# Two conditional attention layers: the next batch's statistics one pass earlier, its transposes ahead of a product

## The chip, the cores and the metric

The kernel runs on one core of one Trainium2 chip. The time is the device time of one execution in microseconds (us), the median of several runs. The engines are TensorE (PE), VectorE (DVE), ScalarE (ACT), GpSimd (POOL) and the queue of SyncE (SP), which issues the transfers. Each runs its own list of instructions in order and waits on semaphores for the others.

## The reference

Four batches of 512 tokens with 256 features go through two layers, each of which normalises its input, attends, normalises again, scales and shifts by a condition, and projects. The change is in layer 0:

```python
b, t, d = x.shape                      # 4, 512, 256
h = num_head                           # 8
dh = d // h                            # 32
xn = _ln(x, ln_w, ln_b)
q = xn @ Wq + bq
k = xn @ Wk + bk + (1.0 - src_mask) * -1000000.0
q = jax.nn.softmax(q.reshape(b, t, h, dh), axis=-1)
k = jax.nn.softmax(k.reshape(b, t, h, dh), axis=1)
v = ((xn @ Wv + bv) * src_mask).reshape(b, t, h, dh)
att = jnp.einsum('bnhd,bnhl->bhdl', k, v)
y = jnp.einsum('bnhd,bhdl->bnhl', q, att).reshape(b, t, d)
emb_out = (jax.nn.silu(emb) @ W_emb + b_emb)[:, None, :]
scale, shift = jnp.split(emb_out, 2, axis=2)
hh = _ln(y, ln2_w, ln2_b) * (1.0 + scale) + shift
hh = jax.nn.silu(hh) @ W_out + b_out
return x + hh
```

Layer 1 has 16 heads of 16 features and softmax attention over 512x512 scores for each head.

## The kernel before

The tokens of a batch are four tiles of 128 on the partitions (`NT` = 4), the features two tiles of 128 (`KT` = 2). Each engine's order is written out by hand, once for each engine, with semaphores between them. A semaphore that is counted by batch is a `Signal`; a `Chain` makes an engine wait for its own instruction before the next.

Layer 0 is a pipeline of two stages. Stage A of a batch takes the statistics of x (`norm_stats`: four BN_STATS, a copy into `spare`, four BN_AGGR into `mean_var`), lets POOL make `rstd` from the variance (`norm`), normalises (`norm_apply`, four tiles of `xn_in`), transposes on PE (`a_turn`), makes keys (`a_keys`) and queries with values (`a_qv`), and the exponentials of both. Stage B transposes the exponentials (`b_turn`), multiplies keys by values (`b_attention`, the product of 256 features by 512 tokens that is called the key-value product here; DVE scales it into `att`), multiplies the queries by `att` (`b_output`), normalises the result y (`xn_mid`, `b_turn_xn`), and goes through tanh (ACT), silu (DVE, `tanh_h`) and the output product (`b_project`), which DVE adds to x (`residual`).

`layer0` runs `stage_a(0)`, with the rest of the setup in it, then `both(b)` for b = 0 and 1 in a loop, then `both(2, early=True)`, in which layer 1 begins as well. These three are called pass 0, pass 1 and pass 2. Pass b does stage B of batch b and stage A of batch b+1, interleaved. In the profile pass 0 begins on PE at 42.9 us, pass 1 at 68.5 us, pass 2 at 92.9 us.

In DVE's order a pass begins with `new.stats()` of batch b+1, then `old.attention()` (copy of `film_now`, reciprocal `k_rec`, and, when PE's product is there, the two instructions that write `att`), then the four tiles of `xn_in`, then `old.sums()` (`q_sum`, `q_rec`), the mask, and `old.output()` (y, its statistics), `new.keys`, `xn_mid` and so on, with `old.residual()` last. On PE a pass begins with 16 transposes (`b_turn`), the key-value product, and 8 transposes of `xn_in` (`a_turn`).

Of the kernel before, what the change touches and what calls it, by code (L numbers as in the profile page):

```python
# [60 lines left out]
def build(nc, a, out):  # L61
    with ExitStack() as ctx:
# [52 lines left out]
        stats = [sb(f"stats{i}", [P, NT, 6]) for i in range(2)]  # L115
# [323 lines left out]
        def _(pool):  # L439
# [27 lines left out]
            def norm(i, b):  # L467

                m = i % 2
                pool.wait_ge(stats_ready[i].sem, stats_ready[i].at(b, 1))  # L470
                nc.gpsimd.tensor_tensor(var_eps[m][:, :], mean_var[m][:, :, 1], eps_col[:, :], ALU.add).then_inc(pool_norm[i].sem, 1)  # L471
                pool.wait_ge(pool_norm[i].sem, pool_norm[i].at(b, 1))
                nc.gpsimd.tensor_tensor(rstd[m][:, :], var_eps[m][:, :], minus_half[:, :], ALU.pow).then_inc(rstd_ready[i].sem, 1)  # L473
# [8 lines left out]
            def split(b, f):  # L482

                pool.wait_ge(part0_ready.sem, part0_ready.at(b, f + 1))
                nc.gpsimd.tensor_tensor(qk_rest[:, f, :, :], qk[:, f, :, :], qk_part[:, 0, f, :, :], ALU.subtract  # L485
                                        ).then_inc(rest_ready.sem, 1)
                pool.wait_ge(part1_ready.sem, part1_ready.at(b, f + 1))
                nc.gpsimd.tensor_tensor(qk_part[:, 2, f, :, :], qk_rest[:, f, :, :], qk_part[:, 1, f, :, :], ALU.subtract  # L488
                                        ).then_inc(part2_ready.sem, 1)

            def stage_a(b):
                norm(0, b)
                pool.wait_ge(loaded["vectors"], 16)
                plus_bias(0, b)
                pool.wait_ge(plus_ready[0].sem, plus_ready[0].at(b, 1))
                clear()
                pool.wait_ge(loaded["x_rest"], 16)

            def both(b, early=False):
                norm(0, b + 1)  # L500
                plus_bias(0, b + 1)
                if early:
                    norm(2, 0)
                norm(1, b)
                if early:
                    split(0, 0)

            layer0(pool, stage_a, both)

# [231 lines left out]
        def _(dve):  # L741
# [70 lines left out]
            def norm_stats(i, b, src, step):  # L812

                for n in range(NT):
                    last = token_stats(i, src, n)
                step(last)
                mean_and_variance(i, b)
# [10 lines left out]
            def norm_apply(i, b, src):  # L828
                for n in range(NT):
                    norm_tile(i, b, src, n)  # L830
# [17 lines left out]
                return nc.vector.tensor_copy(dst, by_batch[:, first:first + count, bass.ds(b, 1)].rearrange("p a b -> p (a b)"))  # L848


            class StageA:
                def __init__(self, b):
                    self.b, self.step = b, Chain(dve, dve_a, b)

                def stats(self):
                    norm_stats(0, self.b, tokens_of(self.b), self.step)

                def mask(self):

# [66 lines left out]
            def stage_a(b):  # L926
                weights0()
                st = StageA(b)
                dve.wait_ge(loaded["x_first"], 16)
                st.stats()  # L930
                norm_apply(0, b, tokens_of(b))
                biases0()
                st.mask()
                for f in range(KT):
                    if f == KT - 1:
                        dve.wait_ge(loaded["masks"], 2 * 16)
                    st.keys(f)
                for j in range(2):
                    st.take_qv(2 * j)
                    st.take_qv(2 * j + 1)  # L940
                    st.centre(j)
                rest_of_setup()
                dve.wait_ge(loaded["x_rest"], 16)

            def both(b, early=False):
                new, old = StageA(b + 1), StageB(b, 4, 6)
                new.stats()
                old.attention()
                norm_apply(0, b + 1, tokens_of(b + 1))
                old.sums()  # L950
                new.mask()
                if early:
                    norm_stats(2, 0, tokens_of(0), Chain(dve, dve_pre, 0))
                old.output()
                new.keys(0)
                new.keys(1)
                if early:
                    norm_apply(2, 0, tokens_of(0))
                norm_apply(1, b, y)
                new.take_qv(0)  # L960
                new.take_qv(1)
                new.centre(0)
                old.silu()
                new.take_qv(2)
                new.take_qv(3)
                new.centre(1)
                old.residual()

            layer0(dve, stage_a, both)
# [138 lines left out]
        def _(pe):  # L1108
# [122 lines left out]
            def b_turn(b, bank, q_bank):  # L1231
                pe.wait_ge(k_exp_ready.sem, k_exp_ready.at(b, KT))

                pe.wait_ge(q_exp_ready.sem, q_exp_ready.at(b, 1))
                for n in range(NT):
                    for f in range(KT):
                        c = (n % 2) * D + f * P
                        last = nc.tensor.transpose(ps[:, bank + n // 2, c:c + P], k_exp[:, f, n * P:(n + 1) * P], ident)
                last.then_inc(k_tok_ps.sem, 1)
                pe.wait_ge(q_exp_ready.sem, q_exp_ready.at(b, 2))  # L1240
                for n in range(NT):
                    for f in range(KT):
                        last = nc.tensor.transpose(ps[:, q_bank + f, n * P:(n + 1) * P], q_exp[:, n, f * P:(f + 1) * P], ident)
                last.then_inc(q_t_ps.sem, 1)
# [34 lines left out]

            def both(b, early=False):  # L1280
                b_turn(b, 4, 2)
                b_attention(b, 4)
                a_turn(b + 1)
                b_output(b, 6)

                a_keys(b + 1)
                a_qv(b + 1, (0, 1))
                if early:
                    keep_warm(WARM_EARLY, EARLY_BANK)

                    turn_xn(2, 0, 0, EARLY_BANK)
                b_turn_xn(b, (4, 6) if early else (4, 5))
                if early:
                    pe.wait_ge(xnt_ready[1].sem, xnt_ready[1].at(0, 1))
                    turn_xn(2, 0, 1, EARLY_BANK)
                a_qv(b + 1, (2,))
                if early:
                    pe.wait_ge(xnt_ready[1].sem, xnt_ready[1].at(0, 2))
                    qk_half(0, EARLY_BANK, 0)
                    qk_half(0, EARLY_BANK, 1)  # L1300
                a_qv(b + 1, (3,))
                if early:
                    pe.wait_ge(qk_ready.sem, qk_ready.at(0, 1))
                    qk_half(1, EARLY_BANK, 0)
                    qk_half(1, EARLY_BANK, 1)
                b_project(b, 6)
# [238 lines left out]
```

## Time and profile before

| | us |
|---|---|
| median of 3 runs | 445.7 |
| lowest, highest run | 445.46, 449.43 |
| span of the profiled execution | 445.0 |
| PE busy in it | 401.5 |
| DVE busy in it | 330.9 |
| ACT busy in it | 243.0 |
| POOL busy in it | 89.8 |
| mean granted TensorE clock | 0.973 |

The span runs from the first to the last instruction of the profiled execution. Its own time as a run isn't listed apart from the three; the lowest of these lies 0.5 us above the span, the median 0.7 us. Layer 0 with the setup takes about the first 125 us of the span, layer 1 the rest. Times below are from the start of the span. In the timelines a row is a merged group of instructions, and a product of 32-bit operands has two records for each instruction, a transpose has one.

### The profile page before, as it was taken

To read this page: it belongs to the slowest core of one execution; us is meant where nothing else is said; L and a number is where in the kernel's file an instruction comes from. 1 tells how busy PE (TensorE), PEld (TensorE's weight loads), DVE (VectorE), ACT (ScalarE), POOL (GpSimd) and SP (SyncE) were. 2 spreads that over 40 slices of the span, in tenths; PEclk is the share of its full clock that TensorE was granted. 3 is DMA by queue.
4 is the path that set the end of the run, shared out by engine and by line. 5 is a ranking of instruction groups with operands and counts; after the bars stand their busy time and mean duration, and the time that the engine had idled before them with its cause. 6 is when DMAs were issued, how large, how long until landed. Compare 5 with 4: busy or idle time off the path is not lost.

```text
span 445.0 us, 6566 instructions
## 1 busy us (share of the span) xinstructions
PE 401.5 (90%) x1971; PEld 184.4 (41%) x1971; DVE 330.9 (74%) x709; ACT 243.0 (55%) x432; POOL 89.8 (20%) x82
## 2 busy tenths in 40 slices
PE   8198998989985899999988999998999998989986
PEld 4045647474473523433522334542343542233334
DVE  4955897989746798676778877788887777888223
ACT  1014253431543116777665787666788657667742
POOL 2950313113035101043101125101024300000000
PEclk9789899999997999999998999999999999999999
DMA  8910000000056401036611026632024552000101
GB/s 244 380 66 2 0 25 0 24 1 1 1 177 178 145 24 50 2 119 192 193 46 28 1 74 184 195 100 74 1 71 135 179 162 73 1 1 1 49 0 47
DMA packets 25768, 36.08 MB, mean 81 GB/s; under 512 B 2120, under 2 KB 21000, under 8 KB 25744
## 3 DMA queue, kind: packets, MB, share of 16 engines
q1 hardware_dynamic: 25744, 35.79, 25.7%
q8 instruction: 12, 0.20, 0.2%
q14 instruction: 12, 0.10, 0.1%
HBM read 20.96 MB, written 14.69 MB: 80 GB/s over the span
## 4 chain that ended last, share of the span: by engine, by line
PE 62%; DVE 20%; issue 7%; ACT 6%; POOL 3%; DMA 1%; SPq 0%; DVEq 0%; ACTq 0%; POOLq 0%
PE ps L1381 12%; PE ps L1205 12%; PE ps L1365 9%; PE ps L1336 9%; DVE row_max L990 8%; PE ps L1191 4%; PE ps L1199 3%; DVE stats L802 2%; PE ps L1176 2%; PE ps L1251 2%; ACT probs L658 2%; POOL rstd L473 2%; PE ps L1395 1%; DVE xn_in L825 1%; DVE xn_mid L825 1%
## 5 line engine op out<-in xcount | busy, mean ns | idle before, releaser
L990 DVE TENSOR_REDUCE row_max<-ps 128x1 f32<-128x512 f32 x256 | 167.5, 686 | 45.0 <-PE ps L1336 44.2
L658 ACT ACTIVATE probs<-ps 128x512 f32<-128x512 f32 x256 | 142.3, 595 | 64.0 <-PE ps L1365 63.3
L1336 PE MATMUL ps<-k_stack,q_stack 99*128 99x512 bf16 x256 | 98.5, 385 | 7.5 <-DVE row_max L990 5.7
L1365 PE MATMUL ps<-q_stack,k_stack 101*128 101x512 bf16 x256 | 96.5, 383 | 5.0 <-ACT probs L658 5.0
L1381 PE MATMUL ps<-probs,v 128*32 128x512 f32 x512 | 70.9, 612 | 0.0
L1365 PEld LDWEIGHTS ps<-q_stack,k_stack 101*128 101x128 bf16 x256 | 24.5, 97 | 66.2 <-ACT probs L658 36.2
L1336 PEld LDWEIGHTS ps<-k_stack,q_stack 99*128 99x128 bf16 x256 | 25.0, 98 | 55.7 <-DVE row_max L990 38.3
L471 POOL TENSOR_TENSOR var_eps<-mean_var,eps_col 128x4 f32<-128x4 f32 x15 | 3.0, 199 | 193.3 <-DVE mean_var L809 193.3
L1205 PE MATMUL ps<-w_out,tanh_h 128*128 128x256 f32 x128 | 30.6, 380 | 0.2
L1114 PE MATMUL ps<-zeros 128*128 128x512 bf16 x87 | 27.7, 416 | 1.2 <-DVE zeros L749 1.2
L1205 PE MATMUL ps<-w_qv,xn_t 128*128 128x512 f32 x64 | 28.8, 592 | 0.0
L485 POOL TENSOR_TENSOR qk_rest<-qk,qk_part 128x1024 f32<-128x1024 f32 x8 | 17.1, 2136 | 57.0 <-ACT qk_part L571 57.0
L1205 PEld LDWEIGHTS ps<-w_out,tanh_h 128*128 128x128 f32 x128 | 24.1, 190 | 6.7 <-DVE tanh_h L835 1.8
L582 ACT ACTIVATE probs<-probs,k_negmax 128x512 f32<-128x512 f32 x8 | 5.8, 722 | 37.9 <-DVE k_negmax L868 37.9
L1199 PE MATMUL ps<-xn_t,w_k 128*128 128x512 f32 x32 | 16.9, 678 | 9.5 <-DVE w_qv L766 9.5
L488 POOL TENSOR_TENSOR qk_part<-qk_rest,qk_part 128x1024 bf16<-128x1024 f32 x8 | 17.0, 2128 | 41.4 <-ACT qk_part L575 41.4
L1381 PEld LDWEIGHTS ps<-probs,v 128*32 128x32 f32 x512 | 11.2, 108 | 22.5 <-issue 18.4
L547 ACT COPY xn_t<-ps 128x512 f32<-128x512 f32 x16 | 8.9, 581 | 21.1 <-PE ps L1176 20.6
L563 ACT ACTIVATE qk<-ps,bias_col 128x512 f32<-128x512 f32 x16 | 11.0, 687 | 16.8 <-PE ps L1191 16.8
L479 POOL TENSOR_TENSOR x<-x,vec 128x1024 f32<-128x1024 f32 (+1 forms) x8 | 18.9, 2363 | 0.0
L1205 PE MATMUL ps<-w_v,xn_t 128*128 128x256 f32 x64 | 17.5, 397 | 0.8 <-ACT qk L563 0.8
L666 ACT COPY max_row<-ps 8x512 bf16<-8x512 bf16 x16 | 8.9, 559 | 16.4 <-PE ps L1349 16.4
(135 smaller groups left out, 519.0 us busy)
## 6 DMA issues: line engine op xcount, KB each, us to landing
scratch<-qk_part SPq DMA_DIRECT2D x16, 384.0 KB, 3.2
q_stack<-scratch SPq DMA_DIRECT2D x16, 384.0 KB
k_stack<-scratch SPq DMA_DIRECT2D x16, 384.0 KB
scratch<-qk_part SPq DMA_DIRECT2D x16, 256.0 KB, 2.5
scratch<-qk_part SPq DMA_DIRECT2D x16, 128.0 KB, 1.8
x<-in_x SPq DMA_DIRECT2D x1, 1536.0 KB, 13.6
out<-x SPq DMA_DIRECT2D x3, 512.0 KB, 3.2
mask_wide<-in_mask_BxSx_fk SPq DMA_DIRECT2D x4, 256.0 KB, 3.2
```

The costliest lines, as they stand in the source:

```text
L479: nc.gpsimd.tensor_tensor(tokens_of(b), tokens_of(b), bias_out[:, layer:layer + 1, :].to_broadcast([P, NT, D]), ALU.add).then_inc(plus_rea ...
L485: nc.gpsimd.tensor_tensor(qk_rest[:, f, :, :], qk[:, f, :, :], qk_part[:, 0, f, :, :], ALU.subtract).then_inc(rest_ready.sem, 1)
L488: nc.gpsimd.tensor_tensor(qk_part[:, 2, f, :, :], qk_rest[:, f, :, :], qk_part[:, 1, f, :, :], ALU.subtract).then_inc(part2_ready.sem, 1)
L658: nc.scalar.activation(probs[:, s % PROBS, hh, :], ps[:, SCORES + u % 3, :], ACT.Exp).then_inc(probs_ready.sem, 1)
L990: nc.vector.tensor_reduce(row_max[:, g, n, m:m + 1], ps[:, MAXIMA + i % 2, :], AX.X, ALU.max).then_inc(a_read.sem, 1)
L1114: mm(ps[:, bank, :], zeros[:, 0:P], zeros[:, :], start=True, stop=True)
L1191: last = mm(ps[:, bank, :], wt[:, half, o * P:(o + 1) * P], xn_t[1][:, half, :], start=(half == 0), stop=(half == KT - 1))
L1199: last = mm(ps[:, bank, :], wt[:, f, o * P:(o + 1) * P], xn_t[0][:, f, :], start=(f == 0), stop=(f == KT - 1))
L1205: last = mm(out_cols, left[:, f, n * P:(n + 1) * P], wt[:, f, 0:width], start=(f == 0), stop=(f == KT - 1))
L1336: mm(ps[:, MAXIMA + i % 2, :], q_stack[0:K_MAX, h, n * P:(n + 1) * P], k_stack[0:K_MAX, h, :], start=True, stop=True).then_inc(a_ps.sem, 1)
L1365: mm(ps[:, SCORES + u % 3, :], k_stack[0:K_EXP, g * HG + hh, m * P:(m + 1) * P], q_stack[0:K_EXP, g * HG + hh, :], start=True, stop=True). ...
L1381: last = mm(ps[32 * hh:32 * hh + 32, OUTPUT, :], v1[:, m, g * HG + hh, :], probs[:, s % PROBS, hh, :], start=(m == 0), stop=(m == NT - 1))
```

## The change

On DVE the statistics of x leave the head of a pass. `stats_in(b + 1)` stands at the end of `stage_a`, so before the loop, and `stats_in(b + 2)` stands in passes 0 and 1 between the last `centre` of stage A and `residual` of stage B. The pass now begins with `norm_apply` of `xn_in`, and `old.attention()` comes behind it. On POOL `norm(0, ...)` moves with the statistics, to the end of `stage_a` and of passes 0 and 1. On PE `a_turn(b + 1)` changes places with `b_attention(b, 4)`. Nothing is added or left out; `self.step.k = 1` keeps the count of the `Chain`, whose first step `stats_in` now takes.

```diff
--- before.py
+++ after.py
@@ -495,15 +495,17 @@
                 pool.wait_ge(plus_ready[0].sem, plus_ready[0].at(b, 1))
                 clear()
                 pool.wait_ge(loaded["x_rest"], 16)
+                norm(0, b + 1)
 
             def both(b, early=False):
-                norm(0, b + 1)
                 plus_bias(0, b + 1)
                 if early:
                     norm(2, 0)
                 norm(1, b)
                 if early:
                     split(0, 0)
+                else:
+                    norm(0, b + 2)
 
             layer0(pool, stage_a, both)
 
@@ -848,12 +850,15 @@
                 return nc.vector.tensor_copy(dst, by_batch[:, first:first + count, bass.ds(b, 1)].rearrange("p a b -> p (a b)"))
 
 
+            def stats_in(b):
+
+                norm_stats(0, b, tokens_of(b), Chain(dve, dve_a, b))
+
+
             class StageA:
                 def __init__(self, b):
                     self.b, self.step = b, Chain(dve, dve_a, b)
-
-                def stats(self):
-                    norm_stats(0, self.b, tokens_of(self.b), self.step)
+                    self.step.k = 1
 
                 def mask(self):
 
@@ -927,7 +932,7 @@
                 weights0()
                 st = StageA(b)
                 dve.wait_ge(loaded["x_first"], 16)
-                st.stats()
+                stats_in(b)
                 norm_apply(0, b, tokens_of(b))
                 biases0()
                 st.mask()
@@ -941,12 +946,12 @@
                     st.centre(j)
                 rest_of_setup()
                 dve.wait_ge(loaded["x_rest"], 16)
+                stats_in(b + 1)
 
             def both(b, early=False):
                 new, old = StageA(b + 1), StageB(b, 4, 6)
-                new.stats()
+                norm_apply(0, b + 1, tokens_of(b + 1))
                 old.attention()
-                norm_apply(0, b + 1, tokens_of(b + 1))
                 old.sums()
                 new.mask()
                 if early:
@@ -964,6 +969,8 @@
                 new.take_qv(2)
                 new.take_qv(3)
                 new.centre(1)
+                if not early:
+                    stats_in(b + 2)
                 old.residual()
 
             layer0(dve, stage_a, both)
@@ -1279,8 +1286,8 @@
 
             def both(b, early=False):
                 b_turn(b, 4, 2)
+                a_turn(b + 1)
                 b_attention(b, 4)
-                a_turn(b + 1)
                 b_output(b, 6)
 
                 a_keys(b + 1)
```

DVE, start of pass 2 (`stats` here of x, `mean_var` its mean and variance; passes 0 and 1 have the same order with register instructions between), before:

```order
L802 BN_STATS stats<-x 128x6 x4
L807 COPY spare<-stats 128x1
L809 BN_AGGR mean_var<-stats 128x2 x4
L848 COPY film_now<-by_batch 128x4
L897 RECIPROCAL k_rec<-k_sum 128x2
L901 SCALAR_TENSOR_TENSOR att<-ps,k_rec,consts 128x128 x2
L825 TENSOR_SCALAR xn_in<-x,mean_var,rstd 128x256 x4
L907 TENSOR_REDUCE q_sum<-probs 128x32
L908 RECIPROCAL q_rec<-q_sum 128x32
L861 TENSOR_SCALAR mask_wide<-mask_wide 128x512
```

The same engine after the change, from the last instruction of the moved statistics in pass 1 through the two halves of the residual (`x<-ps,x`) and the loop's branch to `att` of pass 2:

```order
L811 BN_AGGR mean_var<-stats 128x2 x4
L844 REGISTER_ALU
L846 ISA
L846 TENSOR_TENSOR x<-ps,x 128x512
L846 ISA
L846 TENSOR_TENSOR x<-ps,x 128x512
L288 REGISTER_ALU
L288 COMPARE_AND_BRANCH
L827 TENSOR_SCALAR xn_in<-x,mean_var,rstd 128x256 x4
L850 COPY film_now<-by_batch 128x4
L902 RECIPROCAL k_rec<-k_sum 128x2
L906 SCALAR_TENSOR_TENSOR att<-ps,k_rec,consts 128x128 x2
```

The statistics stand ahead of the residual of the pass before, `xn_in` is first in the pass, and `att` and `q_sum` come behind `xn_in` directly.

PE, start of pass 2 (`ps<-consts,...` are transposes; `k_tok` is the transposed exponential of the keys, L1251 the key-value product), before:

```order
L1238 MATMUL ps<-consts,probs 128x128 x8
L1243 MATMUL ps<-consts,probs 128x128 x8
L1251 MATMUL ps<-probs,k_tok 128x128 x8
L1176 MATMUL ps<-consts,xn_in 128x128 x8
L1261 MATMUL ps<-att,q_t 128x128 x8
L1199 MATMUL ps<-xn_t,w_k 128x512 x4
```

and after:

```order
L1245 MATMUL ps<-consts,probs 128x128 x8
L1250 MATMUL ps<-consts,probs 128x128 x8
L1183 MATMUL ps<-consts,xn_in 128x128 x8
L1258 MATMUL ps<-probs,k_tok 128x128 x8
L1268 MATMUL ps<-att,q_t 128x128 x8
L1206 MATMUL ps<-xn_t,w_k 128x512 x4
```

The eight transposes of `xn_in` stand ahead of the key-value product, and the product of queries and `att` follows that product directly.

## Rows read from the trace of the kernel before

**Rows 1.** Page, busy time of each engine, and the chain that ended last by engine

```profile
PE 401.5 (90%) x1971; PEld 184.4 (41%) x1971; DVE 330.9 (74%) x709; ACT 243.0 (55%) x432; POOL 89.8 (20%) x82
...
PE 62%; DVE 20%; issue 7%; ACT 6%; POOL 3%; DMA 1%; SPq 0%; DVEq 0%; ACTq 0%; POOLq 0%
```

**Rows 2.** Waits in layer 0: who waited for whom, total us, times, longest

```profile
PE ps L1176 <- DVE xn_in L825: 3.9, 4, 1.1
```

**Rows 3.** Timeline of PE, pass 1: start us, length us, line, what [idle before, releaser]

```profile
68.48 1.04 PE L1238 MATMUL ps<-consts,probs 128*128 128x128 f32 x8
69.35 1.04 PE L1243 MATMUL ps<-consts,probs 128*128 128x128 f32 x8
70.70 2.05 PE L1251 MATMUL ps<-probs,k_tok 128*128 128x128 f32 x16 [0.31 <-ACT k_tok L597]
73.85 1.73 PE L1176 MATMUL ps<-consts,xn_in 128*128 128x128 f32 x8 [1.10 <-DVE xn_in L825]
75.42 1.95 PE L1261 MATMUL ps<-att,q_t 128*128 128x128 f32 x16
...
89.39 3.72 PE L1205 MATMUL ps<-w_out,tanh_h 128*128 128x256 f32 x16
```

**Rows 4.** Timeline of DVE, pass 1, from the end of pass 0

```profile
67.50 0.69 DVE L844 TENSOR_TENSOR x<-ps,x 128x512 f32 x1
...
69.40 1.39 DVE L802 BATCH_NORM_STATS2 stats<-x 128x6 f32 x4
...
70.90 0.37 DVE L809 BATCH_NORM_AGGREGATE mean_var<-stats 128x2 f32<-128x6 f32 x4
...
72.86 0.61 DVE L901 SCALAR_TENSOR_TENSOR att<-ps,k_rec,consts 128x128 f32<-128x128 f32 x2 [1.47 <-PE ps L1251]
73.39 1.37 DVE L825 TENSOR_SCALAR xn_in<-x,mean_var,rstd 128x256 f32 x4
74.67 1.22 DVE L907 TENSOR_REDUCE q_sum<-probs 128x32 f32<-128x1024 f32 x1
...
77.67 1.23 DVE L912 TENSOR_TENSOR y<-ps,q_rec 128x1024 f32<-128x1024 f32 x1
...
83.66 1.38 DVE L825 TENSOR_SCALAR xn_mid<-y,mean_var,rstd 128x256 f32<-128x256 f32 x4
...
88.04 1.29 DVE L835 SCALAR_TENSOR_TENSOR tanh_h<-tanh_h,half_h 128x512 f32<-128x512 f32 x2 [0.28 <-ACT tanh_h L558]
```

**Rows 5.** Timeline of POOL, pass 1

```profile
71.62 1.01 POOL L473 TENSOR_TENSOR rstd<-var_eps,minus_half 128x4 f32<-128x4 f32 x1
```

**Rows 6.** Timeline of all engines, start of pass 0

```profile
45.00 1.40 DVE L802 BATCH_NORM_STATS2 stats<-x 128x6 f32 x4 [0.26 <-DVE by_batch L796]
...
45.58 2.70 PE L1251 MATMUL ps<-probs,k_tok 128*128 128x128 f32 x16
...
47.23 1.03 POOL L473 TENSOR_TENSOR rstd<-var_eps,minus_half 128x4 f32<-128x4 f32 x1
...
50.22 1.21 DVE L907 TENSOR_REDUCE q_sum<-probs 128x32 f32<-128x1024 f32 x1
```

**Rows 7.** Timeline of all engines, pass 2

```profile
92.94 1.04 PE L1238 MATMUL ps<-consts,probs 128*128 128x128 f32 x8
...
99.07 1.21 DVE L907 TENSOR_REDUCE q_sum<-probs 128x32 f32<-128x1024 f32 x1
...
109.82 1.38 DVE L825 TENSOR_SCALAR xn_in<-x,mean_var,rstd 128x256 f32<-128x256 f32 x4
```

**Rows 8.** Stretches of 1 us: length, PE busy (instructions), granted clock, DMA share, GB/s

```profile
42.00:43.00 1.00, 0.12 (x1) 1.00 0.00 0
...
44.00:45.00 1.00, 1.00 (x7) 0.50 0.00 0
...
47.00:48.00 1.00, 1.00 (x10) 0.93 0.00 0
...
139.00:140.00 1.00, 0.39 (x1) 0.65 1.03 337
```

## The prediction

> **What bounds the kernel now.** I read the page first, for which engine is on the chain that ended last: PE is busy 90% of the span and makes 62% of the chain, DVE 20% [rows 1]. Then the waits of the three layer-0 passes, to see what stops PE there: it waits 3.9 us in four waits for the first tile of `xn_in`, 1.1 us at the longest [rows 2]. Then the timelines of PE and DVE in pass 1, side by side, to see what each wait hangs on. PE has two gaps in the pass: 0.31 us ahead of the key-value product (for ACT's copy of the transposed keys) and 1.10 us behind it, for `xn_in` [rows 3]. That is 1.4 us of a pass of 24.46 us (68.48 to 92.94) [rows 3, 7]. The reader should see why `xn_in` is late: on DVE it stands behind `att`, and `att` waits for the key-value product, which ends at 72.75 [rows 3, 4].
>
> The same timeline shows a second bound. From `att` at 72.86 DVE runs with no idle time in any of its rows up to `xn_mid`: `q_sum` 74.67, y 77.67, `xn_mid` 83.66 [rows 4]. PE's transposes of `xn_mid` feed tanh, tanh feeds silu at 88.04 (DVE had waited 0.28 us for it), and silu lets the output product begin at 89.39 [rows 3, 4]. PE has its own work of about the same length up to there, so the two are level: what delays either delays the pass. The time of a pass is therefore set by how soon `q_sum` starts, and not by PE's gaps alone.
>
> **The change, pass 1.** I call 68.48, where PE begins, the pass's start, and use the trace's own distances.
>
> The moved statistics start where the residual started, 67.50. The last step of them, `mean_var`, follows their start by 70.90 - 69.40 = 1.50, so 69.00. POOL's `rstd` ends 72.63 - 70.90 = 1.73 behind that, at 70.73 [rows 4, 5]; one semaphore hop more, 0.11 (product's end 72.75 to `att` 72.86), makes 70.84. DVE has by then done the two halves of the residual (the statistics last 1.8, to 69.3, the halves 0.60 each with the last one visible 0.69 long, to 70.6), so the wait for POOL is the later one by 0.2. The statistics and POOL's share cost nothing where they stand now except this: the residual is late by 1.8 and nobody in layer 0 waits for it but the next instruction on DVE. `xn_in` starts at 70.84 in place of 73.39. On POOL the pair of `norm` now comes last in the pass, where POOL has nothing queued behind it, and SP's queue isn't touched: both at nothing.
>
> PE is through the 16 transposes at 69.35 + 1.04 = 70.39. Its `a_turn` starts 0.46 behind `xn_in` (73.85 - 73.39), so 71.30, a gap of 0.91. The next PE instruction follows `xn_in` by 75.42 - 73.39 = 2.03, since the transposes are paced by DVE's tiles: the key-value product starts at 72.87 in place of 70.70. Its ACT copy is long done, so the gap of 0.31 is gone.
>
> The product is followed by `att` after 72.86 - 70.70 = 2.16: 75.03. Nothing of PE lies between product and `b_output` any more, so PE waits for `att`, 0.61 and a hop of 0.1: `b_output` at 75.74, before 75.42. On PE alone the pass loses 0.3: gaps of 0.31 and 1.10 have become 0.91 and about 0.8.
>
> On DVE the price is higher. `q_sum` now follows `att` directly (0.53, the distance at which the next instruction followed it before, 72.86 to 73.39): 75.56 against 74.67, **+0.89**. DVE idles from about 72.3 (tiles, `film_now`, `k_rec`) to 75.03, 2.7 us, where it had idled 1.47, and everything that stands behind `att` in its order is held: `q_sum`, the mask, y, the keys, `xn_mid`, silu. With the distances of [rows 4] unchanged the output product starts 0.89 later and so does pass 2.
>
> **Pass 2.** Start at 92.94, `q_sum` at 99.07, 6.13 behind [rows 7]. After the change `xn_in` is 70.84 - 68.48 = 2.36 behind the start and `q_sum` 4.72 behind that, 7.08 in all: **+0.95**. DVE works on to the `xn_in` of layer 1 at 109.82 [rows 7], on which PE waits, so this passes through too.
>
> **Pass 0.** Here the statistics can't come earlier: they sit behind the setup on DVE and start at 45.00 in both kernels, and `rstd` ends at 48.26 [rows 6]. Before, that time was covered: PE had the key-value product from 45.58 to 48.28 in it. After the change PE has only the end of its transposes (to about 45.8), and stands until 48.37 + 0.46 = 48.83, **3 us**. Then as above: `q_sum` at 48.37 + 4.72 = 53.09 against 50.22, **+2.87**.
>
> Sum without the clock: 2.87 + 0.89 + 0.95 = **4.7 us**. All of layer 1 hangs on this chain, so none is given back there.
>
> **The clock.** In pass 0 the granted clock was 1.00 at 42 to 43 us, where PE was busy 0.12 of 1 us; it was 0.50 (1.2 of 2.4 GHz) at 44 to 45 and came back at 47 to 48. At 139 us it fell again, in a stretch where PE did 0.39 of 1 us [rows 8]. A 3 us gap at 45.8, followed by eight transposes that wait for DVE's tiles, is more idle than either. So I expect the half level for part or all of the key-value product of pass 0. At full clock it takes 2.05 [rows 3]; at half twice that. The price lies between 0 (no fall where it matters) and 2 us; I take 1.5, as it would lie over most of the product. The Trainium skill (TensorE: Matmul & The Clock Gate, Part 1) says that the low level is the default and activity lifts it; by that the fall is likely too, and the trace agrees (0.50 at 44 to 45 us, behind the light stretch). Elsewhere the falls may shift against the work: a bound of 1 us either way, about what the stretch behind 139 us costs in work at half rate.
>
> The profiled execution is 445.0 long, the median run 445.7; I add the change to the median. **445.7 + 4.7 + 1.5 = 451.9 us.**
>
> **Rivals.**
> A. *No loss of clock where it counts*: 445.7 + 4.7 = 450.4. For it: PE's falls come rarely (mean clock 0.973 over the span). Against: the 3 us gap.
> B. *Only pass 0 pays.* If the tie between DVE and PE in the later passes has slack on DVE, they cost 0.3 each, PE's share alone: 445.7 + 2.9 + 0.6 = 449.2. Against it: `att` to `xn_mid` has no idle row on DVE, and silu started 0.28 us late for lack of tanh.
> C. *The clock falls in every pass.* The 16 transposes, a gap and 8 more transposes make 4.4 us (68.48 to 72.87) with no product among them, where before the longest was 1.9 + 0.3. If the product then ran at half clock in passes 1 and 2 too, at 1.9 each, the time would be 455.7. Against it: PE's new gaps in these passes are under 1 us each, less than the 1.10 that it bears in each pass now [rows 3]. The Trainium skill (TensorE: Matmul & The Clock Gate, Part 4) says that transposes do not count as busy in the same way; that speaks for this case, and no stretch here tests it, as before a product always stood between the two groups.
> D. *Faster.* If the 1.10 us wait for `xn_in` is what sets each pass and nothing comes in its place, the three waits are won: 445.7 - 3.3 = 442.4. The place is PE between the two groups of transposes; it is decided by when `xn_in` starts: before 69.9 in pass 1 the gap of 0.91 would be gone, and if `q_sum` did not wait for `att` behind the later product, DVE would hold nothing up. The order has `q_sum` behind `att`, and POOL's 1.73 us keep `xn_in` at 70.8.
>
> **How the numbers follow.** Forecast 0.44, A 0.28, B 0.13, C 0.07, D 0.08. A measurement of this kernel can tell about 1%, 4.5 us, from no change. The forecast and C lie above 450.2, A on it (I give 0.16 of its 0.28 to slower, the rest to within 1%), B within, D just within, with 0.02 for a larger gain: slower 0.67, same 0.31, faster 0.02. The range leaves out C and D: from B, 449.0, to the forecast with the whole product of pass 0 at half clock and 1 us of other shifts, 453.6.
>
> **What the profile after would show.** PE in pass 0 idle for about 3 us ahead of the transposes of `xn_in`, and a granted clock of 0.50 in or before the key-value product there. In pass 1 two PE gaps of 0.8 to 0.9 us, the first for `xn_in` (released by DVE), the second for `att`; DVE idle 2.7 us ahead of `att`; `q_sum` to output product as long as before (89.39 - 74.67 = 14.72). Start to start of the passes 25.35 in place of 24.46 us. I would be wrong if `q_sum` came later and the output product not, or if the gaps of PE ahead of `xn_in` were gone.

## The result and the profile after

| | before | after |
|---|---|---|
| median of 4 runs, us | 445.94 | 452.52 |
| lowest, highest run | 445.46, 449.43 | 448.54, 453.15 |
| ratio of the runs to those of before, 95% interval | | 1.0107 [1.0058, 1.0156] |
| span of the profiled execution | 445.0 | 451.3 (its own time 453.15) |
| mean granted TensorE clock | 0.973 | 0.966 |

The change makes the kernel slower, by 6.6 us between the medians and by 0.6 to 1.6% in the interval; 451.9 was forecast. The forecast counted from 445.7, the median of three runs of the kernel before; with the fourth run it is 445.94, so the forecast's own sum, 6.2, stands against 6.6. The chain that ended last is led by the same engines as before [rows 1]. Of the page of the kernel after, busy time by engine and the chain's shares:

```profile
PE 402.6 (89%) x1971; PEld 185.0 (41%) x1971; DVE 328.5 (73%) x709; ACT 243.0 (54%) x432; POOL 89.9 (20%) x82
...
PE 61%; DVE 22%; issue 6%; ACT 5%; POOL 4%; DMA 1%; SPq 0%; DVEq 0%; ACTq 0%; POOLq 0%
```

The loss is found by cutting both spans at the places where PE starts the 16 transposes of a pass (`ps<-consts,probs`, L1245 and L1250 after the change, L1238 and L1243 before). The ends of the stretches are in the fences of this document and in [rows 3, 7]; pass 0 of the kernel before began at 42.88 and its pass 2 ended at 124.68.

| us | before | after | difference | forecast |
|---|---|---|---|---|
| setup, to the start of pass 0 | 42.88 | 43.48 | +0.60 | 0 |
| pass 0 | 25.60 | 29.84 | **+4.24** | +2.87 and 1.5 for the clock |
| pass 1 | 24.46 | 24.68 | +0.22 | +0.89 |
| pass 2 | 31.74 | 31.71 | -0.03 | +0.95 |
| the rest, to the span's end | 320.32 | 321.59 | +1.27 | 0 |
| span | 445.0 | 451.3 | +6.30 | +6.2 |

**Pass 0** cost 4.24 us, near the 4.37 that were forecast for it, but out of other parts. PE's timeline of the kernel after, from the transposes of the exponentials to the product of queries and `att` (start, length, line, what, idle before and its releaser), answers to [rows 6]:

```profile
43.48 1.09 PE L1245 MATMUL ps<-consts,probs 128*128 128x128 f32 x8 [1.13 <-DVE emb L787]
44.41 1.04 PE L1250 MATMUL ps<-consts,probs 128*128 128x128 f32 x8
49.40 2.30 PE L1183 MATMUL ps<-consts,xn_in 128*128 128x128 f32 x8 [3.95 <-DVE xn_in L827]
51.48 3.62 PE L1258 MATMUL ps<-probs,k_tok 128*128 128x128 f32 x16
55.90 2.05 PE L1268 MATMUL ps<-att,q_t 128*128 128x128 f32 x16 [0.79 <-DVE att L906]
```

PE stands 3.95 us ahead of the transposes of `xn_in`: the statistics and GpSimd's `rstd` had run under the key-value product before, and there is no product there now. (3 us were forecast. The 16 transposes ended 1.97 us behind the start of the pass here and 2.90 in the kernel before, where the clock was at 0.50 under them [rows 8].) Then the product takes 3.62 us, against 2.05 in [rows 3]. The stretches of 1 us show why (PE busy and instructions, then the granted clock):

```profile
47.00:48.00 1.00, 0.00 (x0) 1.00 0.00 0
48.00:49.00 1.00, 0.00 (x0) 0.65 0.00 0
...
52.00:53.00 1.00, 1.00 (x7) 0.50 0.00 0
...
54.00:55.00 1.00, 1.00 (x6) 0.50 0.00 0
55.00:56.00 1.00, 0.21 (x2) 0.94 0.00 0
```

PE stood from 45.45 to 49.40 us. The clock was still 1.00 up to 48, fell to 0.50 between 48 and 49, and came back at 55 us, when the product was over.

VectorE's rows give the parts. Of the kernel before (to be read with `q_sum` at 50.22 and y at 53.21), with GpSimd's addition of the output bias:

```profile
50.53 2.36 POOL L479 TENSOR_TENSOR x<-x,vec 128x1024 f32 x1
51.95 1.22 DVE L861 TENSOR_SCALAR mask_wide<-mask_wide 128x512 f32<-128x512 f32 x1
```

Of the kernel after (`xn_in` at 48.93, y at 58.05):

```profile
55.76 1.21 DVE L912 TENSOR_REDUCE q_sum<-probs 128x32 f32<-128x1024 f32 x1
57.48 0.43 DVE L866 TENSOR_SCALAR mask_wide<-mask_wide 128x512 f32<-128x512 f32 x1
```

`q_sum` is 12.28 us behind the start of the pass and was 7.34 behind it, 4.94 later. From `xn_in` to `q_sum` it is 6.83 us here and 4.63 in pass 1 of the same trace, at the full clock (rows below). So 2.20 is the price of the half clock, over the transposes and the product, and 2.74 that of the wait and the order. Then y follows `q_sum` after 2.29 us and not after 2.99, and 4.94 - 0.70 is the 4.24. What gives the 0.70 back is the mask instruction, 0.43 us in place of 1.22; the same is read more closely in pass 1.

**Passes 1 and 2** cost next to nothing. PE of the kernel after in pass 1, to be read against [rows 3]:

```profile
73.32 1.04 PE L1245 MATMUL ps<-consts,probs 128*128 128x128 f32 x8
74.19 1.04 PE L1250 MATMUL ps<-consts,probs 128*128 128x128 f32 x8
76.27 1.73 PE L1183 MATMUL ps<-consts,xn_in 128*128 128x128 f32 x8 [1.04 <-DVE xn_in L827]
77.84 1.95 PE L1258 MATMUL ps<-probs,k_tok 128*128 128x128 f32 x16
80.58 2.05 PE L1268 MATMUL ps<-att,q_t 128*128 128x128 f32 x16 [0.78 <-DVE att L906]
```

The gaps are those forecast, 1.04 for `xn_in` and 0.78 for `att`, where they had been 0.31 and 1.10. VectorE in the same pass, to be read against [rows 4]:

```profile
75.81 1.38 DVE L827 TENSOR_SCALAR xn_in<-x,mean_var,rstd 128x256 f32 x4 [0.43 <-POOL rstd L473]
...
79.91 0.61 DVE L906 SCALAR_TENSOR_TENSOR att<-ps,k_rec,consts 128x128 f32<-128x128 f32 x2 [2.58 <-PE ps L1258]
80.44 1.21 DVE L912 TENSOR_REDUCE q_sum<-probs 128x32 f32<-128x1024 f32 x1
...
82.17 0.43 DVE L866 TENSOR_SCALAR mask_wide<-mask_wide 128x512 f32<-128x512 f32 x1
82.74 1.22 DVE L917 TENSOR_TENSOR y<-ps,q_rec 128x1024 f32<-128x1024 f32 x1
```

`q_sum` is 7.12 us behind the start of the pass, 0.93 later than before (6.19), as forecast. But y follows `q_sum` after 2.30 us and not after 3.00 as in [rows 4]. Between them stands the mask instruction, and that takes 0.43 us here. It had taken 1.23, in the kernel before, whose VectorE and GpSimd timelines have at that place:

```profile
76.41 1.23 DVE L861 TENSOR_SCALAR mask_wide<-mask_wide 128x512 f32<-128x512 f32 x1
74.99 2.37 POOL L479 TENSOR_TENSOR x<-x,vec 128x1024 f32 x1
```

There it ended at 77.64, 0.28 behind the end of GpSimd's addition of the output bias (74.99 + 2.37 = 77.36). In the kernel after, GpSimd is done earlier against VectorE:

```profile
77.41 2.36 POOL L479 TENSOR_TENSOR x<-x,vec 128x1024 f32 x1
```

77.41 + 2.36 = 79.77, ahead of the mask at 82.17. The mask is 0.80 us shorter, and y gets 0.70 of the 0.93 back, from a pair of instructions that no longer meet, which the forecast had not looked at. The 0.22 that stay are PE's: y starts 0.11 behind the end of the product of queries and `att` (80.58 + 2.05 = 82.63).

In pass 2 `q_sum` is 7.00 behind the start (98.00 to 105.00), 0.87 later than before. The mask takes 0.43 us; in the kernel before it took 1.32, from 100.70, beside the addition from 99.38 to 101.74. The `xn_in` of layer 1, for which PE waits, is 16.84 behind the start (114.84) and was 16.88 (109.82).

### The profile page after: what moved, and what is told of

Its sections match the earlier page's. It is cut to its first block, busy times and chain, and to the rows that moved or that the text cites. A ratio compares the mean times of both kernels' runs of the same rounds, so it can differ in the third digit from the quotient of the medians.

```text
span 451.3 us, 6573 instructions
## 1 busy us (share of the span) xinstructions
PE 402.6 (89%) x1971; PEld 185.0 (41%) x1971; DVE 328.5 (73%) x709; ACT 243.0 (54%) x432; POOL 89.9 (20%) x82
## 4 chain that ended last, share of the span: by engine, by line
PE 61%; DVE 22%; issue 6%; ACT 5%; POOL 4%; DMA 1%; SPq 0%; DVEq 0%; ACTq 0%; POOLq 0%
PE ps L1388 12%; PE ps L1212 10%; PE ps L1372 10%; PE ps L1343 9%; DVE row_max L997 7%; PE ps L1198 4%; DVE stats L804 3%; PE ps L1206 3%; PE ps L1183 3%; POOL rstd L473 2%; PE ps L1258 2%; ACT probs L660 2%; PE ps L1402 1%; DVE xn_mid L827 1%; PE ps L1268 1%
## 5 line engine op out<-in xcount | busy, mean ns | idle before, releaser
L1121 PE MATMUL ps<-zeros 128*128 128x512 bf16 x87 | 26.6, 401 | 1.2 <-DVE zeros L751 1.2
L565 ACT ACTIVATE qk<-ps,bias_col 128x512 f32<-128x512 f32 x16 | 11.0, 687 | 16.8 <-PE ps L1198 16.8
L549 ACT COPY xn_t<-ps 128x512 f32<-128x512 f32 x16 | 9.0, 581 | 16.8 <-PE ps L1183 16.3
L1212 PEld LDWEIGHTS ps<-w_qv,xn_t 128*128 128x128 f32 x64 | 11.9, 190 | 14.1 <-issue 14.1
```

The lines of the kernel that those rows point to most:

```text
L1121: mm(ps[:, bank, :], zeros[:, 0:P], zeros[:, :], start=True, stop=True)
L1212: last = mm(out_cols, left[:, f, n * P:(n + 1) * P], wt[:, f, 0:width], start=(f == 0), stop=(f == KT - 1))
```

## The experiments

All are timed beside the kernel before on the same chip. The table has the medians, the ratio to the kernel before (over all runs, so not the quotient of the two medians), and what the cut of the span at the same places gives.

| kernel | median | before beside it | ratio, 95% interval | pass 0 | pass 1 | pass 2 |
|---|---|---|---|---|---|---|
| before | | | | 25.60 | 24.46 | 31.74 |
| after | 452.52 | 445.94 | 1.0107 [1.0058, 1.0156] | 29.84 | 24.68 | 31.71 |
| e1 statistics alone | 446.88 | 446.98 | 1.0002 [0.9976, 1.0027] | 25.53 | 24.37 | 31.75 |
| e2 product first | 441.66 | 446.98 | 0.9889 [0.9851, 0.9927] | 25.15 | 22.48 | 29.56 |
| e3 order alone | 457.16 | 446.98 | 1.0261 [1.021, 1.0311] | 29.27 | 27.65 | 34.64 |
| e4 written out | 451.22 | 446.98 | 1.0132 [1.0084, 1.018] | 29.51 | 24.56 | 31.71 |
| e5 pass 0 old | 446.2 | 446.79 | 1.0003 [0.9972, 1.0034] | 25.58 | 24.56 | 31.72 |
| e6 warm | 448.41 | 446.79 | 1.004 [1.0006, 1.0075] | 27.94 | 24.57 | 31.72 |
| e7 bias late | 454.55 | 446.79 | none | 30.12 | 25.47 | 33.06 |
| e8 sums first | 449.2 | 446.79 | 1.0057 [1.0023, 1.0091] | 29.83 | 24.69 | 30.09 |
| e9 bias after mask | 444.39 | 446.15 | none | 25.40 | 24.27 | 30.84 |
| e10 mask first | 450.78 | 446.15 | 1.0126 [1.0068, 1.0184] | 28.91 | 24.79 | 31.35 |

e7 and e9 have no ratio, since their four runs spread too far (444.09 to 457.21 and 436.73 to 446.18 us). Their medians say nothing here; they are read by the lengths of instructions and passes in their traces.

### e1: the statistics moved, both orders as before

```diff
@@ VectorE, both @@
-                norm_apply(0, b + 1, tokens_of(b + 1))
                 old.attention()
+                norm_apply(0, b + 1, tokens_of(b + 1))
@@ TensorE, both @@
                 b_turn(b, 4, 2)
-                a_turn(b + 1)
                 b_attention(b, 4)
+                a_turn(b + 1)
```

The edit is against the kernel after.

> The statistics and POOL's norm are moved as in the change; PE has the key-value product ahead of the transposes again, and VectorE has att ahead of xn_in, as before. Theory (the order of product and transposes is what costs): passes 1 and 2 as long as before (24.5 us for pass 1), the whole within 1 us of the kernel before, q_sum 6.2 us behind the start of pass 1. Rival (the late residual, or statistics and rstd in their new place, cost by themselves): 3 us or more slower than before, with a longer pass 1.

Measured: 446.88, ratio 1.0002; passes of 25.53, 24.37 and 31.75 us, `q_sum` 6.12 behind the start of pass 1 (67.50 to 73.62). The moved statistics cost nothing and, alone, win nothing: `xn_in` still stands behind `att` in VectorE's order, so it can't start sooner. The rival falls.

### e3: the order alone, the statistics as before

```diff
@@ VectorE, both @@
                 new.stats()
-                old.attention()
                 norm_apply(0, b + 1, tokens_of(b + 1))
+                old.attention()
@@ TensorE, both @@
                 b_turn(b, 4, 2)
-                b_attention(b, 4)
                 a_turn(b + 1)
+                b_attention(b, 4)
```

> The kernel before with the order of the change on PE (transposes ahead of the product) and on VectorE (xn_in ahead of att), but with the statistics at the head of the pass. Theory: xn_in starts 4.4 us behind the start of the pass, the product at 6.4, q_sum at 9.0 in place of 6.2; about 2 us more than before in each of passes 1 and 2 and 4 in pass 0: 454 us, and up to 4 more if the granted clock falls in the 3 us gaps of passes 1 and 2. Rival (the order on PE costs nothing, all of the loss is in the statistics): within 1 us of before.

Measured: 457.16, ratio 1.026. PE in pass 1 of this kernel:

```profile
71.14 1.04 PE L1238 MATMUL ps<-consts,probs 128*128 128x128 f32 x8
...
75.86 2.30 PE L1176 MATMUL ps<-consts,xn_in 128*128 128x128 f32 x8 [2.82 <-DVE xn_in L825]
77.95 2.63 PE L1251 MATMUL ps<-probs,k_tok 128*128 128x128 f32 x16
```

`xn_in` comes late, PE stands 2.82 us, and the product (2.63 us) starts 6.81 behind the pass's start (6.4 expected). So the order is what costs, and the early statistics are what makes it bearable in passes 1 and 2: they bring pass 1 from 27.65 to 24.68. Passes 1 and 2 were longer than expected by about 1 us, since the granted clock fell in each of them (it was 0.50 from 76 to 79 us and from 104 to 106), as that expectation had as its upper case. e3 has both orders at once; which of them costs, PE's or VectorE's, is told apart by e2.

### e4 and e5: pass 0 in the old order

e4 changes one line against the kernel after (the first part of this cut); e5 has that line and the parts marked e5:

```diff
@@ layer0 @@
-            with engine.Fori(0, B - 2) as b:
+            for b in range(B - 2):
                 both(b)
@@ VectorE, both (e5) @@
+                if b == 0:
+                    old.attention()
                 norm_apply(0, b + 1, tokens_of(b + 1))
-                old.attention()
+                if b > 0:
+                    old.attention()
@@ TensorE, both (e5) @@
                 b_turn(b, 4, 2)
+                if b == 0:
+                    b_attention(b, 4)
                 a_turn(b + 1)
-                b_attention(b, 4)
+                if b > 0:
+                    b_attention(b, 4)
```

> The change with passes 0 and 1 written out in place of the loop, nothing else: a base for the next experiments, in which pass 0 has its own order. Theory: as the changed kernel, 452 us, pass 1 24.7 us. Rival (the loop's branch or its register instructions cost here): 1 us or more faster.

> The change with passes written out and the old order (product ahead of the transposes on PE, att ahead of xn_in on VectorE) in pass 0 alone; passes 1 and 2 keep the order of the change. Theory (nearly all of the loss is in pass 0): pass 0 falls from 29.5 to about 25.6 us, pass 1 stays at 24.6 and pass 2 at 31.7, the whole about 447 us, within 1 us of the kernel before. Rival (the loss is spread over the passes, as I forecast with 0.9 for each later one): about 1.8 us above the kernel before.

Measured: e4 451.22 with pass 0 of 29.51 us, so writing the loop out changes little. e5 446.2, ratio 1.0003, pass 0 25.58, pass 1 24.56, pass 2 31.72. Pass 0 alone carried the loss: 3.9 us of trace and 1.3% of ratio go with it. (The medians differ by 5.0 us. The traced execution of e4 is the shortest of its four, 449.56, so where the other 1.1 lie is not shown.) The passes that keep the changed order are 0.1 longer than before and equal to it. The rival, which is my forecast's spread over the passes, falls. The mask takes 1.32 us in pass 0 of e5, beside the addition again, and 0.43 in its passes 1 and 2.

### e6: PE kept busy in the gap of pass 0

```diff
@@ TensorE, both, passes written out as in e4 @@
                 b_turn(b, 4, 2)
+                if b == 0:
+                    keep_warm(8, 7)
                 a_turn(b + 1)
                 b_attention(b, 4)
```

> The change with passes written out and eight products of zeros (128x512 bf16, into a free bank) behind the 16 transposes of pass 0, in PE's gap. Theory (half the clock under the product costs up to 2 us of pass 0): the granted clock is 1.00 through the key-value product, which takes about 2.0 in place of up to 3.6 us, and pass 0 falls from 29.5 to about 28 us. Rival (the length of pass 0 is the wait for rstd and the new order alone): the pass stays at 29.5, or gets longer by what the zeros still have to run when xn_in is ready.

Measured: 448.41, ratio 1.004, pass 0 27.94 against 29.51 in e4. PE in pass 0 of e4, then of e6 (L1121 are the zeros, L1258 the key-value product), and a 1 us stretch of each inside the product:

```profile
48.33 2.30 PE L1183 MATMUL ps<-consts,xn_in 128*128 128x128 f32 x8 [2.75 <-DVE xn_in L827]
50.42 3.00 PE L1258 MATMUL ps<-probs,k_tok 128*128 128x128 f32 x16
...
51.00:52.00 1.00, 1.00 (x7) 0.50 0.00 0
```

```profile
44.76 1.89 PE L1121 MATMUL ps<-zeros 128*128 128x512 bf16 x8
49.18 1.74 PE L1183 MATMUL ps<-consts,xn_in 128*128 128x128 f32 x8 [2.53 <-DVE xn_in L827]
50.75 1.95 PE L1258 MATMUL ps<-probs,k_tok 128*128 128x128 f32 x16
...
51.00:52.00 1.00, 1.00 (x12) 1.00 0.00 0
```

With the zeros the clock is 1.00, the transposes take 1.74 (2.30) and the product 1.95 (3.00), together 1.6 us, which is the whole gain of the pass. PE is still idle 2.53 us for `xn_in`. The rival falls. So pass 0's loss in these traces splits into 1.6 for the clock and 2.3 for the rest (27.94 against 25.60), which is the wait and the order less the 0.7 that the mask gives back (it takes 0.43 in e4 and e6 too). In the trace of the kernel after the clock's part was larger, 2.2, since it stayed low to the end of the product; in e4 it came back between 52 and 53 us, ahead of the end.

### e7 and e9: does GpSimd's addition slow the mask?

e7 is an edit of the kernel after, e9 of the kernel before:

```diff
@@ GpSimd, both (e7) @@
+                pool.wait_ge(att_ready.sem, att_ready.at(b, 1))
                 plus_bias(0, b + 1)
@@ GpSimd, both (e9) @@
                 norm(0, b + 1)
+                pool.wait_ge(dve_a.sem, dve_a.at(b + 1, 2))
                 plus_bias(0, b + 1)
```

> The change with one wait more: GpSimd's addition of the output bias to x in layer 0 waits for att, so that it runs beside the mask instruction of VectorE again, as it does in the kernel before. Theory (VectorE's mask instruction is slowed by GpSimd's running beside it): the mask takes 1.2 in place of 0.43 us in all three passes, y starts 0.7 later, pass 1 is 25.3 in place of 24.7 us, pass 2 about 0.9 longer. Rival (the mask's length hangs on something else, its place behind att for one): it stays at 0.43 and nothing moves.

> The kernel before with one wait more: GpSimd's addition of the output bias waits until VectorE's mask instruction is done. Theory (the two slow each other, and VectorE's order from att to xn_mid sets the pass): the mask takes 0.43 in place of 1.2 us; y in pass 1 is then held by PE's product of queries and att, so pass 1 falls by 0.2 to 0.3 only (24.2), and pass 2, where VectorE alone is the bound, by 0.9 (30.9): about 1.4 us faster. Rival (the 0.8 us come back in another VectorE instruction beside which the addition now runs): passes as before, 24.5 and 31.7.

Measured in pass 1 of e7, VectorE and GpSimd, then of e9:

```profile
81.28 1.32 DVE L867 TENSOR_SCALAR mask_wide<-mask_wide 128x512 f32<-128x512 f32 x1
79.96 2.36 POOL L479 TENSOR_TENSOR x<-x,vec 128x1024 f32 x1
```

```profile
76.06 0.43 DVE L862 TENSOR_SCALAR mask_wide<-mask_wide 128x512 f32<-128x512 f32 x1
77.12 1.23 DVE L913 TENSOR_TENSOR y<-ps,q_rec 128x1024 f32<-128x1024 f32 x1 [0.64 <-PE ps L1262]
...
76.80 2.35 POOL L479 TENSOR_TENSOR x<-x,vec 128x1024 f32 x1
```

With the addition beside it the mask takes 1.32 in the kernel after, in all three passes, and ends 0.28 behind the addition (82.60, 82.32). With the addition behind it, it takes 0.43 in the kernel before. Pass 1 of e7 is 25.47, 0.79 longer; its pass 2 33.06, 1.35 longer, of which 0.9 is the mask: the `xn_in` of layer 1 starts 17.7 behind the pass's start, in the kernel after 16.8. The rest lies behind it, where the clock was at 0.50 for most of 117 to 121 us in that trace. Its pass 0 is only 0.28 longer though the mask takes 1.32 there as well: the clock came back between 52 and 53 us, and at 55 in the kernel after. In e9 pass 1 falls by 0.2 (y now waits 0.64 for PE) and pass 2 by 0.9, both as expected: VectorE alone bounds pass 2, while in pass 1 PE's product is ready only 0.2 ahead of where the old mask ended. The rival of e9 falls too: nothing beside the moved addition grew.

The Trainium skill (SBUF — State Buffer, Who interferes with whom) has this as a rule: VectorE's two-port modes, into which a `tensor_scalar` or a copy can fall, and GpSimd take one pair of ports in turn, and who comes second is blocked until the other has finished. These traces agree, with 0.28 us from the end of one to the end of the other at both places.

### e8: `q_sum` and `q_rec` ahead of `att`

```diff
@@ VectorE, both @@
                 norm_apply(0, b + 1, tokens_of(b + 1))
-                old.attention()
                 old.sums()
+                old.attention()
                 new.mask()
```

> The change with q_sum and q_rec ahead of att on VectorE, in the time in which it waits for the key-value product. My forecast's step (q_sum behind att holds the pass by 0.9): pass 1 0.9 us shorter than in the changed kernel, 23.8. Rival, from the trace after (with the mask at 0.43 VectorE is level with PE, and y waits for PE's product of queries and att): pass 1 stays at 24.5 to 24.7 us, and the whole within 1 us of the changed kernel.

Measured: 449.2, pass 1 24.69, pass 2 30.09. In pass 1 VectorE's timeline shows the theory of the trace right:

```profile
80.72 0.42 DVE L866 TENSOR_SCALAR mask_wide<-mask_wide 128x512 f32<-128x512 f32 x1
83.01 1.23 DVE L917 TENSOR_TENSOR y<-ps,q_rec 128x1024 f32<-128x1024 f32 x1 [1.88 <-PE ps L1268]
```

y waits 1.88 us for PE, and the pass has not changed. (The copy of `film_now` now runs beside GpSimd's addition and takes 0.96 us in place of 0.16; it ends at 80.07, as the product does, so `att` loses nothing by it here.) My forecast's step is refuted for pass 1 as it runs. But the rival's other half, that the whole would stay, was wrong in the trace: pass 2 fell by 1.62. (The ratios to the kernel before, 1.0057 and 1.0107, have intervals that overlap, so the times alone don't show it.) There y is not held by PE, since the statistics of layer 1 stand between, and all that leaves VectorE's chain ahead of `xn_mid` counts.

### e2 and e10: `xn_in` early and the product first

```diff
@@ TensorE, both @@
                 b_turn(b, 4, 2)
-                a_turn(b + 1)
                 b_attention(b, 4)
+                a_turn(b + 1)
```

This is e2, against the kernel after. e10 adds on VectorE:

```diff
@@ VectorE, both @@
                 norm_apply(0, b + 1, tokens_of(b + 1))
+                new.mask()
                 old.attention()
                 old.sums()
-                new.mask()
```

> The change with PE's part undone alone: the key-value product ahead of the transposes, while VectorE keeps xn_in at the head of the pass, ahead of att. Theory: xn_in is ready before the product ends, so the transposes follow it without a gap and at full pace, att is made under them, and pass 1 falls from 24.46 to about 22.7 us; pass 2 about 2 us shorter, pass 0 as in the kernel before: about 442 us, 1% faster than before. Rival (the pass is bound by VectorE's order, which still has xn_in ahead of att): pass 1 stays at 24.4 or longer and the whole within 1 us of before.

> The kernel of e2 (statistics early, xn_in first on VectorE, product first on PE) with the mask moved into VectorE's wait of 0.4 us ahead of att. Theory: pass 1 stays at 22.5 us, since y waits for PE there, and pass 2 falls by 0.3 to 0.4, from 29.6 to 29.2: 0.5 us faster than e2 in all, less than a measurement can tell. Rival (the mask now runs beside GpSimd's addition, grows to over 1 us and holds att): pass 1 up by 0.5 us or more.

e2 is the one version whose interval lies below the kernel before: 441.66, ratio 0.989. PE in its pass 1:

```profile
68.89 1.04 PE L1245 MATMUL ps<-consts,probs 128*128 128x128 f32 x8
69.77 1.04 PE L1250 MATMUL ps<-consts,probs 128*128 128x128 f32 x8
71.12 2.05 PE L1258 MATMUL ps<-probs,k_tok 128*128 128x128 f32 x16 [0.31 <-ACT k_tok L599]
73.00 1.04 PE L1183 MATMUL ps<-consts,xn_in 128*128 128x128 f32 x8
73.94 2.05 PE L1268 MATMUL ps<-att,q_t 128*128 128x128 f32 x16
```

`xn_in` starts 2.5 us behind the pass's start, as in the kernel after, and is complete before the product ends, so that the transposes follow with no gap, take 1.04 instead of 1.73 (they no longer wait tile by tile for VectorE), and cover `att`. One gap of 0.31 is left of 1.41. The rival, that `xn_in` ahead of `att` on VectorE holds the pass, falls.

PE's gap is not all of the gain. GpSimd's addition and the mask of e2 in pass 1:

```profile
72.99 2.37 POOL L479 TENSOR_TENSOR x<-x,vec 128x1024 f32 x1
75.54 0.43 DVE L866 TENSOR_SCALAR mask_wide<-mask_wide 128x512 f32<-128x512 f32 x1
```

The addition waits for `xn_in`, which is early, so it is over at 75.36, ahead of the mask. `q_sum` starts 4.92 us behind the start of the pass (73.81), 1.27 sooner than before, and y 7.21 (76.10), 1.98 sooner, which is the gain of the pass: 0.71 of it comes with the mask. In pass 2 it is 1.29 at `q_sum` and 0.90 more behind it. So of the 4.2 us that e2 wins in these two passes about 1.6 come with the mask, which the expectation didn't have. No run has the order of e2 with the addition still beside the mask; e9, which frees the mask alone in the kernel before, wins 0.2 and 0.9.

Against the kernel after, e2 differs in PE's order alone, and that order costs 4.69, 2.20 and 2.15 us in the three passes. That passes 1 and 2 of the kernel after are as long as before is therefore a balance: the early `xn_in` and the mask together give about 2 us in each, and PE's order takes as much away.

e10 was a miss of its theory, and its rival had the size but not the instruction: 450.78, pass 1 up by 2.31 against e2. VectorE and GpSimd in pass 1:

```profile
77.52 0.42 DVE L866 TENSOR_SCALAR mask_wide<-mask_wide 128x512 f32<-128x512 f32 x1
78.08 2.25 DVE L850 COPY film_now<-by_batch 128x4 f32 x1
80.24 0.15 DVE L902 RECIPROCAL k_rec<-k_sum 128x2 f32<-128x2 f32 x1
80.43 0.61 DVE L906 SCALAR_TENSOR_TENSOR att<-ps,k_rec,consts 128x128 f32<-128x128 f32 x2
...
77.95 2.35 POOL L479 TENSOR_TENSOR x<-x,vec 128x1024 f32 x1
```

The mask stayed at 0.42, but it pushed the copy of `film_now`, four elements wide, behind the start of GpSimd's addition at 77.95. The copy then took 2.25 us (0.16 in the kernel after), to the addition's end at 80.30, with `att` queued behind it and PE idle 2.22 us behind that. It is the same contention as in e7, paid by another instruction.

## Why the prediction was right, and where its steps were not

The time and the sign held: 6.2 forecast, 6.3 in the spans, 6.6 in the medians. That the sum fits so closely is luck. The three passes, for which all of the 6.2 was forecast, cost 4.4 in the spans; the other 1.9 lie where nothing was forecast. Of the steps, the wait and the order were right in all three passes (`q_sum` later by 2.74, 0.93 and 0.87; forecast 2.87, 0.89 and 0.95), the clock was priced too low (2.2, forecast 1.5), and a term was missing, the 0.7, 0.7 and 0.9 us by which the mask let what stands behind `q_sum` come sooner.

- *Pass 0, +2.87 for the wait and the order, 1.5 for the clock.* Measured: +4.24, right by two errors that cancel, 0.7 too little for the clock and 0.7 for the mask left out. The bound of 2 us for the clock was too low as well: it priced the product alone (3.62 against 1.95 us), and the paced transposes ahead of it took 0.5 longer too. e6 shows by experiment that the half clock costs (1.6 in its traces); e5 shows that the old order in this pass alone takes the loss away. `xn_in` started 5.45 behind PE's start of the pass (48.93), where 5.49 was forecast (48.37 - 42.88).
- *Pass 1, +0.89, and pass 2, +0.95.* The step "with the distances of [rows 4] unchanged the output product starts 0.89 later" failed. `q_sum` was late by the forecast amount, but the distance from `q_sum` to y was not unchanged: it had held 0.8 us in which the mask waited for GpSimd. From `q_sum` to the output product it is 14.00 us (80.44 to 94.44) and not 14.72, and that `q_sum` came later by 0.93 and the output product only by 0.21 is, nearly, the first sign of being wrong that the prediction named. I had moved the `xn_in` on which GpSimd's addition waits, and had looked at GpSimd for `norm` alone, not at what its addition runs beside. Measured: +0.22 and -0.03. e7 puts the meeting back and with it the 0.8; e9 takes it out of the kernel before.
- *Rival A* (no loss of clock) falls in the trace; one of the four runs, 448.54 at a mean clock of 0.972, may have been such a case, which its time alone does not show. *Rival B* (only pass 0 pays) is right about where the time of the passes went. It named 0.3 for each later pass, PE's share alone, if VectorE has slack; the mask made that slack, and in pass 1 the 0.22 that stay are PE's share. *Rival C* falls: from 73.32 to 77.84 there is no product on PE and the clock stays at 1.00 through it, so this stretch of transposes and one gap, which no row of the kernel before could test, kept the full clock:

```profile
75.00:76.00 1.00, 0.23 (x3) 1.00 0.00 0
76.00:77.00 1.00, 0.73 (x3) 1.00 0.00 0
```

- *Rival D* (faster) named the start of `xn_in` as the point that decides. e2 shows that the same start is early enough if PE keeps the product first: 441.66, near the 442.4 that this rival had.
- The other 1.9 us, setup +0.60 and the rest +1.27, were not forecast. The start of pass 0 lies between 41.70 and 44.82 us in the twelve traces with nothing changed ahead of it but the place of some statistics, so 0.60 is scatter. The rest runs at half clock in two stretches before (at 139 and 242 us) and in three after (147, 247 and 318); traces with one stretch at half clock behind pass 2 have 318.8 to 319.1 us there (e2, e8, e9, e10), with two 319.8 to 321.1 (before, e4, e5, e6), with three 321.5 to 321.7 (after, e1, e3, e7). e1, whose passes are as long as before, has three as well, and e4, which has the change, has two, so I count it as scatter of the clock and not as the change's; that was not tested by itself.

## What to carry to other kernels

When an instruction is moved so that it stops waiting, ask what it was covered by at its first occurrence too: the loop's later passes were balanced here and the first one carried the loss. Here the wait ahead of PE was closed by making its input early, and what cost was to move the consumer ahead of the product that covered the wait: the change without PE's new order is 1.1% faster than before (e2), with it 1.1% slower, and only separating the parts showed it. When a forecast fits, look at its terms too: two of these errors cancelled. Distances read from a trace hold only while the same instructions of the neighbours run beside them: for VectorE, look at what GpSimd does in the same microseconds.

## What the runs showed of the hardware

- A VectorE instruction on SBUF alone can wait out a whole GpSimd addition: the 128x512 mask took 1.22 to 1.32 us beside it and 0.43 without, a 128x4 copy 2.25 to 2.35 us when it came right behind the addition's start (e10), 0.96 to 1.06 when it came later in it (e8), and 0.14 to 0.17 without. The profile counts this as busy, not as idle.
- Other VectorE instructions kept their lengths beside the same addition: y, which reads PSUM (1.23 us), and the four BN_STATS (1.41) in e9, in its pass 2 also the BN_AGGR (0.37) and even a copy, of 128x1 (0.15); `q_sum` in the kernel before (1.22).
- The granted clock was 0.50 behind PE gaps of 2.4 to 4 us with only paced transposes after them (after, e3, e4, e7, e8). It stayed at 1.00 behind gaps of 1.0 us between two groups of transposes (after), behind gaps of 2.2 us ahead of a product (e10, passes 1 and 2), and behind the gap of 2.53 us in e6 that followed the zeros.
